# First layer of a two-layer graph network: head projections one round later, from two buffers

## The chip, the cores and the metric

The program runs on one core of one Trainium2 chip. The metric is device time in microseconds (us), the median of three runs; lower is better. Engines are named as in the profile: PE is TensorE's matmul row, PEld its weight loads, DVE is VectorE, ACT is ScalarE, POOL is GpSimd, SP is SyncE, whose queue starts plain transfers.

## The reference

Two equivariant message-passing layers over a graph of 3125 nodes and 100000 edges, in float32. Each layer is added to the node features `x`. The change touches the first layer only, whose part for one edge is this, cut to what matters:

```
msg_s = (s_n @ Ws_src)[src] + (s_n @ Ws_dst)[dst]         # and msg_v alike, 32 vectors
m1_s, m1_v = _cg_tp(msg_s, msg_v, y0, y1, w1 = rbf @ W_rbf)
a     = leaky(m1_s @ W_alpha) . alpha_dot                 # one logit per head, 4 heads
val_s = m1_s @ Ws_val ; val_v = m1_v @ Wv_val
val_v = val_v * sigmoid(val_s @ Wg) ; val_s = sigmoid(val_s)
m2_s, m2_v = _cg_tp(val_s, val_v, y0, y1, w2)             # the mixed rows
hs = m2_s @ Ws_vlin ; hv = m2_v @ Wv_vlin                 # the head projections
h  = concat(hs, hv)                                       # 160 numbers, stored for each edge
```

Later, softmax weights of `a` over the edges of a node scale `h`, and the sums over each node's edges give the layer's output. The second layer gathers rows once per edge, weighs them and sums them in the same way.

## The kernel before

The edges are cut into 392 steps of 256, two groups (`G = 2`) of 128 edges, one edge to a partition. The first layer is one loop over these steps. Each engine runs its own copy of it, `stage0(t)`, written out by hand, and executes it strictly in the written order; engines meet at counting semaphores in the dictionary `LA`. One pass of `stage0` is called a round here. The loop's body holds eight rounds; the first and the last ones are unrolled, so that a part with an offset into the past (`t + -2`) needs as many rounds more at the end (`tail`).

What one step passes through, with the line of the profile:

- POOL starts four indirect gathers (L654) of the rows of 256 edges, six steps ahead.
- DVE joins and weighs them and ends with the last product into `M` (L1532), which counts `m`. This is the end of DVE's round.
- PE turns `M` into the bank pair `TR1` (`t1`, L800, six transposes; the "first turn"). ACT copies `TR1` to `MT` (`c1`, L1126). PE projects `MT` into `E1` (`e1`, L822 and L824).
- DVE's next round but one opens with L1543 on `E1`, gates the vectors (L1574) and writes the mixed rows `M2` (last L1600), with a part done by ACT (L1149, L1154).
- PE turns `M2` into `TR2` (`t2`, L800 again; the "second turn"). ACT copies `TR2` to `MT2` (`c2`, L1126 again, the first of the two in a round).
- PE projects `MT2` into the single bank `HP` (`hm`, L847 and L849: the head projections), which counts `h`.
- DVE's `head_products` (L1610) waits for `h`, reads `HP`, and `head_values` (L1619) writes the vector half of a stored row and counts `hv`. ACT's `scalars0` (L1164) waits for `hv`, copies the scalar half from `HP` and counts `hs`. SP then stores the row (L507).
- `hm` of the following step waits for `hv` and `hs`, since `HP` is one bank; it also waits for `c2`.

In one round PE's written order is `e1` (step t-1), `t2` (t-2), `t1` (t), `factors0` (t+2, L792, the weights of a coming step), `hm` (t-2). ACT's is the second half of the weighing for t+1 (L1113, L1115), `squash` (L1137, L1138), `c2`, `c1`, `weigh2` (L1149, L1154), the first half of the weighing for t+2 (L1111 to L1115), `scalars0`. DVE's begins with L1543 and ends with L1532; L1610 stands after L1600, and L1619 third from the end.

Of the kernel before, what the change touches and what calls it, by code (L numbers as in the profile page):

```python
# [12 lines left out]
P = 128  # L13
# [4 lines left out]
G = 2  # L18
# [4 lines left out]
S = 64  # L23
# [10 lines left out]
Q = 4  # L34
NS = NCH // Q
# [115 lines left out]
def program(nc, a, out):  # L151
    ctx = ExitStack()
    with ctx:
        def sb(name, shape, dt=F32):
            return ctx.enter_context(nc.sbuf_tensor(name, shape, dt))
# [76 lines left out]
        tabf = flat2(TAB)  # L232
# [26 lines left out]
        MT = sb("MT", [P, 3, G, P])  # L259
        MT2 = sb("MT2", [P, 4, G, P])  # L260
        tr_n = MT2[:, :, :, :].rearrange("p (a b) g e -> p a (b g) e", a=2)
        ohE = sb("ohE", [P, 4, G, P])
# [123 lines left out]
        def _(sp):  # L386
# [123 lines left out]
            def sp0(t, total):  # L510
                load_places(t + 8, total)
                load_rbf(t + 5, total)
                store(t + -2, total)
            loop_steps(sp, Q, NS, False, 8, 2, sp0)

# [224 lines left out]
        def _(pe):  # L740
# [97 lines left out]
            def hm(v, total):  # L838

                if not inside(v, total):  # L840
                    return
                pe.wait_ge(LA["c2"], v.num + 1)
                if v.past(1):
                    pe.wait_ge(LA["hv"], v.num)
                    pe.wait_ge(LA["hs"], v.num)
                for g in range(G):
                    nc.tensor.matmul(HP[:, S * g:S * (g + 1)], MT2[:, 0, g, :], w_hs0[:, :], start=True, stop=True)  # L847
                    for b in range(2):
                        ins = nc.tensor.matmul(HP[:, P + P * g:P + P * (g + 1)], MT2[:, 1 + b, g, :], w_hv0[:, b, :],  # L849
                                               start=(b == 0), stop=(b == 1))  # L850
                ins.then_inc(LA["h"], 1)

            def stage0(t, total):
                e1(t + -1, total)
                t2(t + -2, total)
                t1(t, total)
                factors0(t + 2, total)
                hm(t + -2, total)
            loop_steps(pe, Q, NS, False, 2, 2, stage0)

# [178 lines left out]
        def _(act):  # L1039
# [78 lines left out]

            def copies(v, total, turned, tr, dst, sem_done, freed):
                if not inside(v, total):  # L1120
                    return
                act.wait_ge(LA[turned], v.num + 1)

                if v.past(1):
                    act.wait_ge(LA[freed], v.num)
                nc.scalar.activation(dst[:, 0:3].rearrange("p k g e -> p (k g e)"),  # L1126
                                     tr[:, 0:3 * G, :].rearrange("p a e -> p (a e)"), ACT.Copy).then_inc(LA[sem_done], 1)
# [38 lines left out]
            def stage0(t, total):  # L1166
                weigh0(t + 1, total, 1)
                squash(t + -1, total)
                copies(t + -2, total, "t2", TR2, MT2, "c2", "h")
                copies(t, total, "t1", TR1, MT, "c1", "e1")  # L1170
                weigh2(t + -1, total)
                weigh0(t + 2, total, 0)
                scalars0(t + -2, total)
            loop_steps(act, Q, NS, False, 2, 2, stage0)

# [174 lines left out]
        def _(dve):  # L1350
# [270 lines left out]
            def stage0(t, total):  # L1621
# [10 lines left out]
                mixed_rest(t + -1, total, dots)  # L1632
                up = head_products(t + -2, total)
                crosses = others0(t + 1, total, parts)
                rest_of_s0(t + 1, total, parts)
                head_values(t + -2, total, up)
                rest_of_v0(t + 1, total, parts, crosses)
            loop_steps(dve, Q, NS, False, 1, 2, stage0)
            ch.restart()

# [315 lines left out]
```

## Time and profile before

| | us |
|---|---|
| median of 3 runs | 3863.65 (3860.23 to 3863.86) |
| span of the profiled execution | 4838.8 |
| first layer's loop in it, first to last L1532 | 2942.7 |
| second layer's loop in it, first to last L1863 | 1328.9 |
| everything else in it | 567.2 |

The profiled execution is 975 us longer than the median run. Its span is all that is known of its own time: no time around the span is reported. A row of the profile's costliest groups ends with the idle time of the engine just before these instructions and with what ended it. A row of a time line gives start, duration, engine, line, operation and tiles, a count where several of one kind are merged, and in brackets the idle time before it. An end of a PE row is modelled, a start is recorded.

### The profile page before, as it was taken

How to read it: one execution, taken by the hardware profiler on the slowest of the kernel's cores; microseconds unless marked ns; L12 is line 12 of the kernel's file. 1: busy time of each engine (PE TensorE's matmuls, PEld its weight loads, DVE VectorE, ACT ScalarE, POOL GpSimd, SP SyncE). 2: the span in 40 equal slices, each digit the busy share in tenths (PEclk: the TensorE clock that was granted, in tenths of full speed). 3: DMA queues.
4: the chain of work that ended last, by engine and by line, in shares of the span. 5: the costliest groups of instructions: out<-in, count | busy, mean ns of one | idle time of the engine just before them, and what ended most of it. 6: DMA issues, size and time to landing. Idle time of an engine off the chain costs nothing. (4 is left out here: it accounts for less than half of the span.)

```text
span 4838.8 us, 96593 instructions
## 1 busy us (share of the span) xinstructions
PE 3739.1 (77%) x21340; PEld 2828.7 (58%) x21340; DVE 3611.5 (75%) x12738; ACT 3088.6 (64%) x11217; POOL 2474.0 (51%) x2474
## 2 busy tenths in 40 slices
PE   3677777777777777777777778597788888888887
PEld 3676766666676767766666667487433333333334
DVE  4677777777777777777777778788677877777875
ACT  3566666666666666666666667475666666666664
POOL 3445555555555545555555454011366666666663
PEclk7899999999999999999999999799899998998998
DMA  3222222222222222222222222798233333333333
GB/s 101 64 64 68 72 67 68 67 70 67 66 71 72 67 63 72 68 72 67 66 68 68 64 71 63 228 274 226 60 77 77 77 79 76 79 78 77 81 78 103
DMA packets 296922, 411.02 MB, mean 85 GB/s; under 512 B 98580, under 2 KB 231572, under 8 KB 296596
## 3 DMA queue, kind: packets, MB, share of 16 engines
q0 software_dynamic: 127568, 211.04, 19.0%
q1 hardware_dynamic: 169284, 199.21, 12.7%
q8 instruction: 24, 0.39, 0.0%
q14 instruction: 46, 0.38, 0.0%
HBM read 309.09 MB, written 100.94 MB: 85 GB/s over the span
## 5 line engine op out<-in xcount | busy, mean ns | idle before, releaser
L654 POOL DMA_INDIRECT ACC<-src_tab,idx x784 | 777.2, 991 | 1184.8 <-DVE M L1532 852.2
L721 POOL DMA_INDIRECT ACC<-hid_tab,idx x784 | 828.7, 1057 | 453.6 <-issue 250.7
L800 PE MATMUL TR<-ident,M 128*128 128x128 f32 x4704 | 682.7, 285 | 472.0 <-DVE M L1532 380.3
L654 POOL DMA_INDIRECT TAB<-dst_tab,idx x784 | 767.9, 980 | 261.2 <-issue 260.9
L800 PEld LDWEIGHTS TR<-ident,M 128*128 128x128 f32 x4704 | 549.0, 146 | 554.6 <-DVE M L1532 440.0
L1126 ACT ACTIVATE MT<-TR 128x768 f32<-128x768 f32 x784 | 609.5, 842 | 158.2 <-remote 135.7
L1164 ACT ACTIVATE ACC<-HP 128x128 f32<-128x128 f32 x392 | 109.2, 279 | 750.8 <-DVE ACC L1619 625.8
L1115 ACT ACTIVATE ACC<-W,ACC 128x64 f32<-128x64 f32 x2352 | 587.9, 348 | 0.0
L849 PE MATMUL HP<-w_hv,MT 128*128 128x128 f32 x3136 | 564.4, 306 | 0.0
L1309 ACT ACTIVATE ACC<-TR,y 128x128 f32<-128x128 f32 (+1 forms) x1568 | 421.9, 455 | 208.6 <-remote 100.3
L1610 DVE TENSOR_TENSOR tG<-HP,ACC 128x192 f32<-128x192 f32 x392 | 140.1, 357 | 523.1 <-remote 331.3
L824 PE MATMUL E<-w_mv,MT 128*128 128x128 f32 x3136 | 508.3, 288 | 0.0
L824 PEld LDWEIGHTS E<-w_mv,MT 128*128 128x128 f32 x3136 | 471.8, 204 | 0.0
L849 PEld LDWEIGHTS HP<-w_hv,MT 128*128 128x128 f32 x3136 | 453.9, 208 | 0.0
L999 PE MATMUL HP<-M,ohE 128*128 128x480 f32 x800 | 407.9, 636 | 48.8 <-DVE M L1863 29.3
L822 PE MATMUL E<-w_ms,MT 128*128 128x168 f32 x1568 | 383.0, 328 | 68.2 <-ACT MT L1126 62.9
L847 PE MATMUL HP<-w_hs,MT 128*128 128x64 f32 x1568 | 315.0, 286 | 153.4 <-ACT MT L1126 120.5
L999 PE MATMUL E<-M,ohE 128*128 128x480 f32 x768 | 396.6, 643 | 42.5 <-issue 23.3
L792 PE MATMUL W<-w_rbf,rbf 128*128 128x224 f32 x1568 | 405.7, 384 | 27.2 <-DMA rbf<-in_rbf_line 13.8
L847 PEld LDWEIGHTS HP<-w_hs,MT 128*128 128x128 f32 x1568 | 267.1, 208 | 259.3 <-ACT MT L1126 178.7
L1309 ACT ACTIVATE TAB<-TR,y 128x128 f32<-128x128 f32 (+1 forms) x1568 | 415.7, 430 | 0.5 <-PE TR L984 0.5
L984 PEld LDWEIGHTS TR<-w_edge,ACC 64*128 64x128 f32 x1568 | 126.3, 197 | 441.0 <-issue 196.3
(279 smaller groups left out, 8063.1 us busy)
## 6 DMA issues: line engine op xcount, KB each, us to landing
h_tab<-ACC SPq DMA_DIRECT2D x392, 160.0 KB
SC<-h_tab SPq DMA_DIRECT2D x50, 640.0 KB, 4.9
TAB<-h_tab SPq DMA_DIRECT2D x48, 640.0 KB, 5.1
ACC<-in_e64T SPq DMA_DIRECT2D x98, 256.0 KB
ACC<-src_tab,idx POOLq DMA_INDIRECT x784
TAB<-dst_tab,idx POOLq DMA_INDIRECT x784
ACC<-hid_tab,idx POOLq DMA_INDIRECT x784
agg_tab<-ACC POOLq DMA_DIRECT2D x49, 240.0 KB
```

The lines of the kernel that those rows point to most:

```text
L654: pool.indirect_dma_start(tile[:, v.slot8, g, :], None, table.ap(), bass.IndirectOffsetOnAxis(ap=idx[:, v.sslot, c:c + 1], axis=0))\
L721: pool.indirect_dma_start(gat1[:, v.slot8, g, :], None, hid_tab.ap(), bass.IndirectOffsetOnAxis(ap=idx[:, v.sslot, c:c + 1], axis=0))\
L792: ins = nc.tensor.matmul(W1[:, 224 * g:224 * (g + 1)], rbf[:, v.sslot, v.place, g, :], w_rbf[:, :], start=True, stop=True)
L800: ins = nc.tensor.transpose(to[:, b * G + g, :], Mt[:, g, lo:lo + w], ident[:, :])
L822: nc.tensor.matmul(E1[:, 0, ES * g:ES * (g + 1)], MT[:, 0, g, :], w_ms0[:, :], start=True, stop=True)
L824: ins = nc.tensor.matmul(E1[:, 1, P * g:P * (g + 1)], MT[:, 1 + b, g, :], w_mv0[:, b, :], start=(b == 0), stop=(b == 1))
L847: nc.tensor.matmul(HP[:, S * g:S * (g + 1)], MT2[:, 0, g, :], w_hs0[:, :], start=True, stop=True)
L849: ins = nc.tensor.matmul(HP[:, P + P * g:P + P * (g + 1)], MT2[:, 1 + b, g, :], w_hv0[:, b, :], start=(b == 0), stop=(b == 1))
L999: ins = nc.tensor.matmul(AG[v.sslot][:, 0:MW], ohE[:, v.slot, g, :], M[:, v.par, g, :], start=(v.place == 0 and g == 0), stop=(v.place == ...
L1115: ins = nc.scalar.activation(o[:, 160 + 64 * k:224 + 64 * k], w[:, 160:224], ACT.Copy, scale=y_at(v, g, 1 + k))
L1126: nc.scalar.activation(dst[:, 0:3].rearrange("p k g e -> p (k g e)"), tr[:, 0:3 * G, :].rearrange("p a e -> p (a e)"), ACT.Copy).then_inc( ...
L1309: ins = nc.scalar.activation(WS[v.slot][:, g, P * k:P * k + hi - lo], wg_[:, lo:hi], ACT.Copy, scale=y1[:, v.sslot, c:c + 1])
```

## The change

The head projections of step t-3 run where those of step t-2 ran, and at another place of PE's round: after the second turn and ahead of the first. Since the copy `c2` of the next step is written meanwhile, there are two buffers: `MT2` for even steps, and 768 columns of the tile `TAB` that are free in this loop for odd ones. `copies` takes the number of buffers and waits for the `h` of two steps ago where there are two. `head_products`, `head_values`, `scalars0` and the store move from t-2 to t-3, at unchanged places in their engines' rounds. The loops of PE, ACT, DVE and SP get one round more at the end.

```
+        mixed_turned = [MT2[:, 0:3], tabf[:, 2560:2560 + 3 * G * P].rearrange(...)]
...
-                store(t + -2, total)
-            loop_steps(sp, Q, NS, False, 8, 2, sp0)
+                store(t + -3, total)
+            loop_steps(sp, Q, NS, False, 8, 3, sp0)
...
-                    nc.tensor.matmul(HP[:, S * g:S * (g + 1)], MT2[:, 0, g, :], w_hs0[:, :], ...)
+                    nc.tensor.matmul(HP[:, S * g:S * (g + 1)], mixed_turned[v.par][:, 0, g, :], w_hs0[:, :], ...)
...
             def stage0(t, total):
                 e1(t + -1, total)
                 t2(t + -2, total)
+                hm(t + -3, total)
                 t1(t, total)
                 factors0(t + 2, total)
-                hm(t + -2, total)
-            loop_steps(pe, Q, NS, False, 2, 2, stage0)
+            loop_steps(pe, Q, NS, False, 2, 3, stage0)
...
-                if v.past(1):
-                    act.wait_ge(LA[freed], v.num)
+                if v.past(buffers):
+                    act.wait_ge(LA[freed], v.num + 1 - buffers)
...
-                copies(t + -2, total, "t2", TR2, MT2, "c2", "h")
-                copies(t, total, "t1", TR1, MT, "c1", "e1")
+                copies(t + -2, total, "t2", TR2, mixed_turned[t.par], "c2", "h", 2)
+                copies(t, total, "t1", TR1, MT, "c1", "e1", 1)
...
-                scalars0(t + -2, total)
+                scalars0(t + -3, total)
...
-                up = head_products(t + -2, total)
+                up = head_products(t + -3, total)
...
-                head_values(t + -2, total, up)
+                head_values(t + -3, total, up)
```

On PE, from the end of `e1` into the following round, before the change (`TR2` is the second turn, `TR1` the first, `W1` the factors, `HP` the head projections; the half for the second group of `hm` follows):

```order
L824 MATMUL E1<-w_mv0,MT 128x128 x2
L800 MATMUL TR2<-ident,M2 128x128 [waits a_c2,a_tp,a_m2a]
L800 MATMUL TR2<-ident,M2 128x128 x5
L800 MATMUL TR1<-ident,M 128x128 [waits a_c1,a_m]
L800 MATMUL TR1<-ident,M 128x128 x5
L792 MATMUL W1<-w_rbf,rbf 128x224 [waits a_ws]
L792 MATMUL W1<-w_rbf,rbf 128x224
L847 MATMUL HP<-w_hs0,MT2 128x64 [waits a_hs,a_hv,a_c2]
L849 MATMUL HP<-w_hv0,MT2 128x128 x2
```

The same place of PE after the change; line numbers are higher by one:

```order
L825 MATMUL E1<-w_mv0,MT 128x128 x2
L801 MATMUL TR2<-ident,M2 128x128 [waits a_c2,a_tp,a_m2a]
L801 MATMUL TR2<-ident,M2 128x128 x5
L848 MATMUL HP<-w_hs0,MT2 128x64 [waits a_hs,a_hv,a_c2]
L850 MATMUL HP<-w_hv0,MT2 128x128 x2
...
L801 MATMUL TR1<-ident,M 128x128 [waits a_c1,a_m]
L801 MATMUL TR1<-ident,M 128x128 x5
L793 MATMUL W1<-w_rbf,rbf 128x224 [waits a_ws]
```

The head projections moved ahead of the first turn, with all their waits, so that the first turn and the factors are now queued behind a wait for `hs` and `hv`.

On ACT, the two copies of a round before the change:

```order
L1137 ACTIVATE gate<-E1 128x64 [waits a_vg,a_t2,a_bent]
L1138 ACTIVATE M2<-E1 128x2x2x32
L1126 ACTIVATE MT2<-TR2 128x768 [waits a_h,a_t2]
L1126 ACTIVATE MT<-TR1 128x768 [waits a_e1,a_t1]
L1149 ACTIVATE M2<-M2,ACC 128x64 [waits a_sg]
```

And after it, in a round of an odd step:

```order
L1138 ACTIVATE gate<-E1 128x64 [waits a_vg,a_t2,a_bent]
L1139 ACTIVATE M2<-E1 128x2x2x32
L1127 ACTIVATE TAB<-TR2 128x768 [waits a_h,a_t2]
L1127 ACTIVATE MT<-TR1 128x768 [waits a_e1,a_t1]
L1150 ACTIVATE M2<-M2,ACC 128x64 [waits a_sg]
```

ACT's order is the same; only the target of the first copy alternates.

## Rows read from the trace of the kernel before

**Rows 1.** The profile's page: span, busy time by engine, and one costly group.

```profile
span 4838.8 us, 96593 instructions
...
PE 3739.1 (77%) x21340; PEld 2828.7 (58%) x21340; DVE 3611.5 (75%) x12738; ACT 3088.6 (64%) x11217; POOL 2474.0 (51%) x2474
...
L1610 DVE TENSOR_TENSOR tG<-HP,ACC 128x192 f32<-128x192 f32 x392 | 140.1, 357 | 523.1 <-remote 331.3
```

**Rows 2.** Busy time by stretch: length, then PE, PEld, DVE, ACT, POOL, granted clock.

```profile
88.30:3031.00 2942.70, 2243.99 (x15606) 2033.70 (x15606) 2174.91 (x8588) 1910.68 (x7020) 1538.12 (x1561) 0.93 0.25 68
3449.30:4778.20 1328.90, 1118.90 (x3308) 451.08 (x3308) 1045.03 (x3521) 870.54 (x3248) 870.87 (x826) 0.92 0.32 77
```

**Rows 3.** Lines by themselves: count, shortest, median, longest ns, first and last start.

```profile
L1532 DVE TENSOR_TENSOR M<-ACC x392: 343/351/355, 88.3 to 3031.0; 128x192 f32<-128x192 f32 x196
...
L1863 DVE TENSOR_TENSOR M<-ACC x196: 342/351/358, 3449.3 to 4772.9; 128x192 f32<-128x192 f32 x196
```

**Rows 4.** Time line of DVE in a round of the first layer without a wait.

```profile
1592.56 0.35 DVE L1532 TENSOR_TENSOR M<-ACC 128x192 f32<-128x192 f32 x1
...
1596.16 0.35 DVE L1600 TENSOR_TENSOR M<-fX 128x192 f32<-128x192 f32 x1
1596.43 0.35 DVE L1610 TENSOR_TENSOR tG<-HP,ACC 128x192 f32<-128x192 f32 x1
...
1597.57 0.35 DVE L1619 TENSOR_TENSOR ACC<-HP,tG 128x192 f32<-128x192 f32 x1
...
1598.10 0.35 DVE L1532 TENSOR_TENSOR M<-ACC 128x192 f32<-128x192 f32 x1
1598.37 0.30 DVE L1543 SCALAR_TENSOR_TENSOR la<-E,adot 128x144 f32<-128x144 f32 x1
```

**Rows 5.** Time line of PE in the same round.

```profile
1592.97 0.87 PE L800 MATMUL TR<-ident,M 128*128 128x128 f32 x6 [1.74 <-DVE M L1532]
1593.68 0.94 PE L792 MATMUL W<-w_rbf,rbf 128*128 128x224 f32 x4
1594.57 0.43 PE L847 MATMUL HP<-w_hs,MT 128*128 128x64 f32 x2
...
1595.51 0.66 PE L849 MATMUL HP<-w_hv,MT 128*128 128x128 f32 x4
1596.01 0.45 PE L822 MATMUL E<-w_ms,MT 128*128 128x168 f32 x2
...
1597.48 0.82 PE L800 MATMUL TR<-ident,M 128*128 128x128 f32 x6
```

**Rows 6.** Time line of ACT in the same round.

```profile
1592.41 0.28 ACT L1164 ACTIVATE ACC<-HP 128x128 f32<-128x128 f32 x1 [2.25 <-DVE ACC L1619]
...
1593.66 1.56 ACT L1126 ACTIVATE MT<-TR 128x768 f32<-128x768 f32 x2
1595.04 0.65 ACT L1149 ACTIVATE M<-M,ACC 128x64 f32<-128x64 f32 x2
...
1596.05 0.33 ACT L1111 ACTIVATE ACC<-W 128x128 f32<-128x128 f32 x1
...
1596.43 0.80 ACT L1115 ACTIVATE ACC<-W,ACC 128x64 f32<-128x64 f32 x3
1597.95 0.28 ACT L1164 ACTIVATE ACC<-HP 128x128 f32<-128x128 f32 x1 [0.72 <-DVE ACC L1619]
```

**Rows 7.** Time line of DVE in a round with a wait.

```profile
1519.57 0.38 DVE L1600 TENSOR_TENSOR M<-fX 128x192 f32<-128x192 f32 x1
1520.57 0.36 DVE L1610 TENSOR_TENSOR tG<-HP,ACC 128x192 f32<-128x192 f32 x1 [0.62 <-PE HP L849]
```

**Rows 8.** Time line of PE in that round: its last head projections.

```profile
1518.87 0.66 PE L849 MATMUL HP<-w_hv,MT 128*128 128x128 f32 x4
```

**Rows 9.** Time line of DVE in the second layer, L1863 alone: one short step.

```profile
3699.78 0.35 DVE L1863 TENSOR_TENSOR M<-ACC 128x192 f32<-128x192 f32 x1
...
3702.40 0.35 DVE L1863 TENSOR_TENSOR M<-ACC 128x192 f32<-128x192 f32 x1
```

More of the change, by code:

```diff
@@ L260, in program @@
         MT2 = sb("MT2", [P, 4, G, P])
+        mixed_turned = [MT2[:, 0:3], tabf[:, 2560:2560 + 3 * G * P].rearrange("p (k g e) -> p k g e", k=3, g=G)]
         tr_n = MT2[:, :, :, :].rearrange("p (a b) g e -> p a (b g) e", a=2)
@@ L846, in hm @@
                 for g in range(G):
-                    nc.tensor.matmul(HP[:, S * g:S * (g + 1)], MT2[:, 0, g, :], w_hs0[:, :], start=True, stop=True)
+                    nc.tensor.matmul(HP[:, S * g:S * (g + 1)], mixed_turned[v.par][:, 0, g, :], w_hs0[:, :], start=True, stop=True)
                     for b in range(2):
-                        ins = nc.tensor.matmul(HP[:, P + P * g:P + P * (g + 1)], MT2[:, 1 + b, g, :], w_hv0[:, b, :],
+                        ins = nc.tensor.matmul(HP[:, P + P * g:P + P * (g + 1)], mixed_turned[v.par][:, 1 + b, g, :], w_hv0[:, b, :],
                                                start=(b == 0), stop=(b == 1))
@@ L1117, in weigh0, with copies @@
                     ins.then_inc(LA["ws"], 1)
-            def copies(v, total, turned, tr, dst, sem_done, freed):
+            def copies(v, total, turned, tr, dst, sem_done, freed, buffers):
                 if not inside(v, total):
@@ L1168, in stage0 @@
                 squash(t + -1, total)
-                copies(t + -2, total, "t2", TR2, MT2, "c2", "h")
-                copies(t, total, "t1", TR1, MT, "c1", "e1")
+                copies(t + -2, total, "t2", TR2, mixed_turned[t.par], "c2", "h", 2)
+                copies(t, total, "t1", TR1, MT, "c1", "e1", 1)
                 weigh2(t + -1, total)
                 weigh0(t + 2, total, 0)
-                scalars0(t + -2, total)
-            loop_steps(act, Q, NS, False, 2, 2, stage0)
+                scalars0(t + -3, total)
+            loop_steps(act, Q, NS, False, 2, 3, stage0)
             act.wait_ge(s_flag, 1)
@@ L1632, in stage0 @@
                 mixed_rest(t + -1, total, dots)
-                up = head_products(t + -2, total)
+                up = head_products(t + -3, total)
                 crosses = others0(t + 1, total, parts)
                 rest_of_s0(t + 1, total, parts)
-                head_values(t + -2, total, up)
+                head_values(t + -3, total, up)
                 rest_of_v0(t + 1, total, parts, crosses)
-            loop_steps(dve, Q, NS, False, 1, 2, stage0)
+            loop_steps(dve, Q, NS, False, 1, 3, stage0)
             ch.restart()
```

## The prediction

> **What bounds the kernel now.** I began with the page. By busy time PE leads (77% of the span), DVE follows (75%), and the group that the change is aimed at stands among the costliest: before its 392 instructions of L1610 DVE sat idle for 523.1 us, most of it until something that PE released [rows 1]. That is 523.1 / 392 = 1.33 us a round, and it is the largest sum that the change can be thought to win.
>
> Next I split the span. From the first L1532 to the last lie 2942.7 us and 391 rounds, 7.53 us each; DVE is busy for 2174.9 of them, or 5.56 us a round [rows 2, 3]. The second layer's loop takes 1328.9 us for 392 steps, 391 intervals of 3.40 us (L1863 stands in two forms of 196 each) [rows 2, 3]. All else is 4838.8 - 2942.7 - 1328.9 = 567.2 us [rows 1, 2].
>
> Then I looked for a round without idle time. In one such round DVE goes from one L1532 to the next in 1598.10 - 1592.56 = 5.54 us, with no wait in it: L1610 starts 0.27 after L1600, which is simply the pitch of these instructions [rows 4]. So 5.54 us is what DVE's instructions of a round take back to back, and no change of PE's order alone gets below it. In that round the head projections end by the model at 1595.51 + 0.66 = 1596.17, and L1610 starts at 1596.43 [rows 4, 5]: the reader is to see that `h` is in time there, by 0.26 us.
>
> A round with the wait looks the same on PE: its last head projections end by the model at 1518.87 + 0.66 = 1519.53, and L1600 starts at 1519.57, so that L1610 could follow at 1519.84. It starts at 1520.57, 1.04 us after the modelled end [rows 7, 8]. So the 1.33 us are not a place in PE's order that is too late. They are lateness between the recorded start of these matmuls and the moment at which DVE sees them done.
>
> Does this lateness exist outside the profile? The profiled execution is 4838.8 - 3863.65 = 975 us longer than the median. The shortest step of the second layer is 3702.40 - 3699.78 = 2.62 us, a pitch that DVE can't beat either if this is its bare work, and its busy time there, 1045.0 / 391 = 2.67, says so [rows 2, 9]. If the second layer ran at 2.62 (1024 us) and all else took its profiled 567, the median run would leave 3863.65 - 567.2 - 1024 = 2272 us for the first loop, 5.81 a round. So at most 5.81 - 5.54 = 0.27 us of idle time is left in a round of the median run, if the rest of the kernel isn't faster than in the profile; that is 106 us, not 523. Any slower step of the second layer makes it less: at 2.8 us the first loop would have 5.63. I take the median run to be close to the round without a wait, and make the sum from that round.
>
> **The change part by part.** All times are those of the round of [rows 4 to 6], which hangs on the profiled execution's own clock; what they give is a difference per round that I add to the median.
>
> Head projections ahead of the first turn. They wait for `hs`, since `HP` stays one bank. L1164 ends at 1592.41 + 0.28 = 1592.69 [rows 6]; from an end to PE's start lies 0.06 (L1532 ends at 1592.91, L800 starts at 1592.97) [rows 4, 5]. So they start at 1592.75, before M is ready at 1592.91 but only by 0.16, and PE is held for 1596.01 - 1594.57 = 1.44 [rows 5]. The idle gap of PE that the move seems to fill is thus not there for it. The first turn starts at 1594.19 in place of 1592.97, 1.22 later, and the factors at 1594.90 in place of 1593.68.
>
> Who waits for the turn: ACT's second copy. The turn's 0.87 ends at 1595.06 [rows 5], and with 0.06 the copy starts at 1595.12. Today the two copies fill ACT from 1593.66 to 1595.04, 0.69 each, so the second starts at 1594.35 [rows 6]. It moves by 0.77, and ACT's work behind it with it: the copy to 1595.81, L1149 to L1154 for 1596.05 - 1595.04 = 1.01 to 1596.82, the first half of the weighing for 0.97 (L1111 at 1596.05 to the end of three L1115 at a pitch of some 0.20 from 1596.43) to 1597.79. L1164 has its input when L1619 ends, 1597.92, and starts at 1597.95 [rows 4, 6]. So 0.16 of ACT's idle 0.72 is left, and nothing moves on. The factors are ready near 1595.85, before L1111 needs them at 1596.82.
>
> Who waits for the copy: `e1`. The copy lasts 1593.66 + 1.56 - 1594.35 = 0.87 and ends at 1595.99; with 0.06 `e1` starts at 1596.05. Today it starts at 1596.01, behind the head projections [rows 5, 6]. So it moves by 0.04. It is issued by 1597.48, its matmuls end some 0.16 after that, and L1543 needs them at 1598.37 [rows 4, 5]: 0.7 us are left.
>
> Head products. `h` comes near 1594.35 for a need at 1596.43: the margin grows from 0.26 to 2.1 us. This is the gain of the change, and in a round without lateness it buys nothing. In the sum: 0 us a round.
>
> The second buffer and the looser wait of `copies` cost nothing: the same copy with another address. SP's store waits for the `hv` and `hs` of the same round as before, so the loads of places and factors that are queued behind it keep their time. POOL's gathers wait for `m` alone, and M's time doesn't move.
>
> One round more at the end. The last step's projections must wait for the read of `HP` by the step before, and run by themselves: about their own length more, 1596.17 - 1594.57 = 1.6 us [rows 5].
>
> Sum: 392 x 0 + 1.6 us. With the median, 3863.65 + 1.6 = 3865.
>
> **A rule against the change.** PE's head projections stay bound to L1164, which reads `HP` until 1592.69, 0.22 us before M is ready [rows 4, 6]. The Trainium skill, in "Perfetto Trace Analysis", section "Matmuls", says that independent groups of matmuls should rotate through different PSUM banks, so that reading one out overlaps the next group's matmuls; the change doubles only the buffer in SBUF. By that rule, with a second bank, they could start when the second turn is issued; here that would save a tenth of a microsecond of PE, for which nothing waits, so the sum would be the same.
>
> **Rivals.**
> - Lateness outside the profile (faster). If the 0.27 us a round that the budget leaves are all waits of L1610, and the margin of 2.1 us removes them, the time is 3863.65 - 106 + 2 = 3760. If half of them are, 3812. For it speaks that L1610 owns most of the idle time of DVE in the profile; against it that the same lateness then falls on the first turn, now queued behind twelve matmuls, where ACT has 0.16 us to spare, and that any slowness of the second layer eats the budget. I take 3820 as its middle.
> - The Trainium skill ("Perfetto Trace Analysis", section "Summary: the profiler window per engine type") says that a matmul's end in the profile is an estimate and the way of its semaphore isn't in it. By that rule the whole 1.04 us would be PE's own and stand in every run. The budget contradicts it: 391 rounds of 7.53 with 1024 and 567 make 4535, not 3864.
> - The first turn late (slower). The 0.16 us on ACT are the tightest place of the new order. They decide: a turn that DVE, or here ACT, sees more than 0.16 us after the modelled end pushes L1164, then the second half of the weighing, then L1506 of DVE, and then `hs` and the next head projections, a circle. At 0.23 late in every round that is 0.07 x 391 = 27 us: 3892. Today the turn comes after an idle gap of PE; then it comes after 12 matmuls without one.
> - It doesn't help the wait at all (`h` still late): in the round above that needs lateness of 2.1 us, which would be larger than the 1.04 of [rows 7, 8]. I give it no time of its own; it would give no change.
>
> **How the numbers follow.** No change: 0.50, at 3865, with its own range from 3858 to 3872. Faster by lateness removed: 0.30, at 3820. Slower by the turn: 0.20, at 3892. About 0.2%, some 8 us, is what a measurement of this kernel tells from no change. For 8 in 10 the range has to take in the weaker two thirds of the faster case and most of the slower one: 3815 to 3892.
>
> **What would show it.** In the profile after, idle time before L1610 (now one line lower) should fall from 523 us to below 50; that of the first head projection should be ended by L1164, not by a copy; L1164's own idle time should shrink; M's waiters, the turns, should be ended by PE's own queue. L1543 should take part of the wait that L1610 loses, since PE's lateness stays, so the profiled span falls by less than 523. Wrong would be: a first loop in which L1506 waits for L1115, which would mean that the turn is late on ACT; or a median that falls with the profiled span, which would mean that lateness isn't the profile's.

## The result, and the profile after

The changed kernel takes 3873.36 us (median of 10 runs, 3871.49 to 3879.12); the kernel before, run beside it, 3864.04 (10 runs). The ratio is 1.0024, 95% interval 1.0016 to 1.0032. So the change costs some 9 us, just past the 0.2% that the prediction called the limit of what can be told.

The execution behind [rows 1 to 9] was a disturbed one, 975 us above the median of its kernel; the kernel before was therefore profiled once more (first experiment, span 3863.7), and all comparisons below use that profile. The lines of the changed kernel are one higher than those of the kernel before.

From the page of the changed kernel, the lines that answer to [rows 1], and the group of ACT's copies:

```profile
span 3872.4 us, 96687 instructions
...
PE 3499.0 (90%) x21340; PEld 2646.1 (68%) x21340; DVE 3558.4 (92%) x12738; ACT 3096.6 (80%) x11217; POOL 2476.2 (64%) x2474
...
L1127 ACT ACTIVATE MT<-TR 128x768 f32<-128x768 f32 x588 | 485.6, 826 | 210.8 <-PE TR L801 210.8
```

DVE's busy time is that of [rows 1] less 53 us, in a span that is 966 us shorter: DVE is the engine that bounds the kernel, at 92%, not PE.

Busy time by stretch, columns as in [rows 2]: the first layer's loop and the second layer's, in the kernel before profiled again, then in the changed kernel.

```profile
88.90:2291.80 2202.90, 2100.11 (x15606) 1871.14 (x15606) 2130.95 (x8589) 1886.25 (x7020) 1580.03 (x1562) 1.00 0.34 90
2709.00:3803.80 1094.80, 1031.03 (x3308) 419.91 (x3308) 1037.41 (x3521) 862.33 (x3252) 851.95 (x827) 1.00 0.39 94
```

```profile
88.40:2299.60 2211.20, 2091.88 (x15594) 1879.93 (x15594) 2129.68 (x8587) 1927.36 (x7019) 1564.67 (x1562) 1.00 0.34 90
2722.00:3811.80 1089.80, 1029.24 (x3308) 419.48 (x3308) 1036.97 (x3521) 862.27 (x3251) 847.26 (x827) 1.00 0.39 94
```

The loss is in the first layer's loop: 2211.2 - 2202.9 = 8.3 us over 391 rounds, with DVE's busy time the same. A round takes 2202.9 / 391 = 5.634 us before and 5.655 after. The second layer's 5 us in the other direction are no effect of the change; the kernel with the two buffers alone (below) shows 1089.7 there too. Over all profiles of this document but that of [rows 1 to 9] this loop, which no edit touches, takes 1088 to 1098 us. So a few microseconds between two medians need not come from the first loop, and below the loop's own length and its rounds decide.

Groups of the first loop from 150 to 2250 us (count, busy us, mean ns, idle time before it and what ended it), kernel before and then changed kernel:

```profile
L1610 DVE TENSOR_TENSOR tG<-HP,ACC 128x192 f32<-128x192 f32 x373 | 130.3, 349 | 0.0
...
L1506 DVE TENSOR_TENSOR M<-ACC 128x192 f32<-128x192 f32 x373 | 133.9, 359 | 14.8 <-ACT ACC L1115 14.6 <-DVE svy L1549 0.2
L1574 DVE TENSOR_TENSOR V<-gate,vals 128x192 f32<-128x192 f32 x373 | 133.7, 359 | 49.7
...
L1164 ACT ACTIVATE ACC<-HP 128x128 f32<-128x128 f32 x373 | 103.6, 278 | 286.7 <-DVE ACC L1619 286.0 <-issue 0.8
```

```profile
L1611 DVE TENSOR_TENSOR tG<-HP,ACC 128x192 f32<-128x192 f32 x372 | 129.3, 347 | 0.0
...
L1507 DVE TENSOR_TENSOR M<-ACC 128x192 f32<-128x192 f32 x371 | 133.0, 359 | 18.6 <-ACT ACC L1116 18.6
L1575 DVE TENSOR_TENSOR V<-gate,vals 128x192 f32<-128x192 f32 x371 | 133.5, 360 | 54.7 <-DVE vals L1557 11.4
...
L1165 ACT ACTIVATE ACC<-HP 128x128 f32<-128x128 f32 x372 | 103.3, 278 | 56.4 <-DVE ACC L1620 26.6 <-issue 10.7
...
L848 PE MATMUL HP<-w_hs,MT 128*128 128x64 f32 x744 | 137.5, 267 | 42.1 <-ACT ACC L1165 31.6
```

("issue" is time in which an engine waited for nothing that the profile shows.)

Three things are to be seen. The wait that the change was aimed at, 523 us in [rows 1], is 0.0 here in the kernel before: there was nothing to win. ACT's slack before the copy of the head's scalars went from 286.7 to 56.4 us, 0.77 to 0.15 a round. And two DVE rows grew by 4 to 5 us each, L1507 and L1575. Neither is the head's.

An ordinary round of the changed kernel, as time lines (DVE, ACT, PE):

```profile
965.03 0.35 DVE L1533 TENSOR_TENSOR M<-ACC 128x192 f32<-128x192 f32 x1
...
970.57 0.35 DVE L1533 TENSOR_TENSOR M<-ACC 128x192 f32<-128x192 f32 x1
```

```profile
967.57 0.81 ACT L1127 ACTIVATE MT<-TR 128x768 f32<-128x768 f32 x1 [0.58 <-PE TR L801]
...
970.42 0.28 ACT L1165 ACTIVATE ACC<-HP 128x128 f32<-128x128 f32 x1
```

```profile
966.72 0.82 PE L801 MATMUL TR<-ident,M 128*128 128x128 f32 x6
...
968.43 0.55 PE L823 MATMUL E<-w_ms,MT 128*128 128x168 f32 x2
```

It takes 970.57 - 965.03 = 5.54 us, the same as [rows 4]. Against M's start, ACT's second copy has moved from 1.79 [rows 4, 6] to 2.54 us, while L1165 (5.39) has not moved and `e1`'s matmuls (3.40, before 3.45) hardly have.

**Where the 8 us are.** The loop's body is eight rounds long, and it makes 47 passes. Sorting the rounds by their place in the body, means over 44 passes, six of the eight agree within 0.02 us. The first is 5.973 us before and 6.068 after, the seventh 5.629 and 5.690. That is 0.095 + 0.061 us a pass, x 47 = 7.3 us of the 8.3.

The first round of a pass, kernel before: ACT around its loop's branch, and DVE.

```profile
944.25 0.28 ACT L1164 ACTIVATE ACC<-HP 128x128 f32<-128x128 f32 x1 [0.72 <-DVE ACC L1619]
944.77 0.34 ACT L1113 ACTIVATE ACC<-W,ACC 128x96 f32<-128x96 f32 x1 [0.25 <-issue]
```

```profile
943.87 0.35 DVE L1619 TENSOR_TENSOR ACC<-HP,tG 128x192 f32<-128x192 f32 x1
...
945.28 0.35 DVE L1549 TENSOR_TENSOR svy<-E,ACC 128x192 f32<-128x192 f32 x1
945.95 0.36 DVE L1506 TENSOR_TENSOR M<-ACC 128x192 f32<-128x192 f32 x1 [0.32 <-ACT ACC L1115]
```

The same place in the changed kernel:

```profile
947.81 0.28 ACT L1165 ACTIVATE ACC<-HP 128x128 f32<-128x128 f32 x1 [0.20 <-DVE ACC L1620]
948.34 0.34 ACT L1114 ACTIVATE ACC<-W,ACC 128x96 f32<-128x96 f32 x1 [0.25 <-issue]
```

```profile
947.35 0.35 DVE L1620 TENSOR_TENSOR ACC<-HP,tG 128x192 f32<-128x192 f32 x1
...
948.76 0.34 DVE L1550 TENSOR_TENSOR svy<-E,ACC 128x192 f32<-128x192 f32 x1
949.51 0.36 DVE L1507 TENSOR_TENSOR M<-ACC 128x192 f32<-128x192 f32 x1 [0.41 <-ACT ACC L1116]
```

Both kernels stop here. ACT copies the head's scalars, branches back, and only then weighs the second group for the product on which DVE waits: from L1549 to L1506 it takes 0.67 us, against 0.27 in an ordinary round. In the changed kernel it is 0.75. The difference arises one step earlier: L1164 starts 0.03 us behind the end of L1619 (944.25 against 944.22), L1165 0.11 behind the end of L1620 (947.81 against 947.70). From there on both run alike (0.52 and 0.53 to the weighing). The order of ACT's instructions at the end of the body, of before and of after, shows why (`hv` counts the head values, `st0` and `st1` the stores out of a slot, one of the four buffers that SP stores rows from):

```
403 L1164 ACTIVATE ACC<-HP 128x2x64 [waits a_st1,a_hv]
404 L338 REGISTER_ALU
405 L338 COMPARE_AND_BRANCH
```

```
402 L1164 REGISTER_ALU [waits a_hv]
403 L1165 ACTIVATE ACC<-HP 128x2x64 [waits a_st0]
404 L339 REGISTER_ALU
405 L339 COMPARE_AND_BRANCH
```

The copy also waits for its slot to be stored, against a count that is worked out in a register when it changes. In program order that arithmetic stands behind the wait for the head values. The traces show it by the copy's delay behind `hv` (counted from the semaphore's increment, 0.01 us after the end of L1619): 0.02 us in six rounds of the body, 0.11 and 0.12 in two. With steps two rounds back these two are the first and the seventh; with steps three back, the first and the last, ahead of the branch.

The stop in the seventh round: DVE in the kernel before, then in the changed one.

```profile
978.99 0.35 DVE L1549 TENSOR_TENSOR svy<-E,ACC 128x192 f32<-128x192 f32 x1
979.32 0.36 DVE L1506 TENSOR_TENSOR M<-ACC 128x192 f32<-128x192 f32 x1
979.59 0.35 DVE L1556 TENSOR_TENSOR vals<-E,svy 128x192 f32<-128x192 f32 x1
980.08 0.36 DVE L1574 TENSOR_TENSOR V<-gate,vals 128x192 f32<-128x192 f32 x1
```

```profile
982.81 0.35 DVE L1507 TENSOR_TENSOR M<-ACC 128x192 f32<-128x192 f32 x1
983.07 0.35 DVE L1557 TENSOR_TENSOR vals<-E,svy 128x192 f32<-128x192 f32 x1
983.67 0.36 DVE L1575 TENSOR_TENSOR V<-gate,vals 128x192 f32<-128x192 f32 x1 [0.24 <-DVE vals L1557]
```

Before, L1506 came 0.33 us behind L1549 where 0.27 is the pitch; after, that pitch is kept, and L1575 comes 0.60 behind L1557 where 0.48 is the pitch. The stop is in every pass at the same instruction, 0.06 and 0.11 us long in the mean, and nothing that either row waits for comes in that time. Why it changed its row was not settled.

### The profile page after: what moved, and what is told of

Same layout as the page of the kernel before. It is cut to its first block and busy times, and to the rows that moved or that the text cites. A ratio compares the mean times of both kernels' runs of the same rounds, so it can differ in the third digit from the quotient of the medians.

```text
span 3872.4 us, 96687 instructions
## 1 busy us (share of the span) xinstructions
PE 3499.0 (90%) x21340; PEld 2646.1 (68%) x21340; DVE 3558.4 (92%) x12738; ACT 3096.6 (80%) x11217; POOL 2476.2 (64%) x2474
## 5 line engine op out<-in xcount | busy, mean ns | idle before, releaser
L1127 ACT ACTIVATE MT<-TR 128x768 f32<-128x768 f32 x588 | 485.6, 826 | 210.8 <-PE TR L801 210.8
L801 PE MATMUL TR<-ident,M 128*128 128x128 f32 x4704 | 642.5, 273 | 5.7 <-DVE M L1533 4.4
L793 PE MATMUL W<-w_rbf,rbf 128*128 128x224 f32 x1568 | 364.2, 355 | 15.9 <-DMA rbf<-in_rbf_line 13.7
L823 PEld LDWEIGHTS E<-w_ms,MT 128*128 128x128 f32 x1568 | 236.2, 190 | 203.2 <-ACT MT L1127 168.2
L1000 PE MATMUL E<-M,ohE 128*128 128x480 f32 x768 | 359.0, 590 | 13.5 <-DVE M L1864 12.7
L985 PE MATMUL TR<-w_edge,ACC 64*128 64x224 f32 x1568 | 256.4, 404 | 33.6 <-ACT TAB L1310 31.0
L793 PEld LDWEIGHTS W<-w_rbf,rbf 128*128 128x128 f32 x1568 | 268.1, 192 | 16.8 <-issue 13.8
L1114 ACT ACTIVATE ACC<-W,ACC 128x96 f32<-128x96 f32 x784 | 262.2, 334 | 11.7 <-issue 11.6
L850 PE MATMUL HP<-w_hv,TAB 128*128 128x128 f32 x1568 | 261.0, 289 | 0.0
L850 PE MATMUL HP<-w_hv,MT 128*128 128x128 f32 x1568 | 260.0, 288 | 0.0
```

Source lines behind the costliest of these rows:

```text
L793: ins = nc.tensor.matmul(W1[:, 224 * g:224 * (g + 1)], rbf[:, v.sslot, v.place, g, :], w_rbf[:, :], start=True, stop=True)
L801: ins = nc.tensor.transpose(to[:, b * G + g, :], Mt[:, g, lo:lo + w], ident[:, :])
L823: nc.tensor.matmul(E1[:, 0, ES * g:ES * (g + 1)], MT[:, 0, g, :], w_ms0[:, :], start=True, stop=True)
L850: ins = nc.tensor.matmul(HP[:, P + P * g:P + P * (g + 1)], mixed_turned[v.par][:, 1 + b, g, :], w_hv0[:, b, :], start=(b == 0), stop=(b == 1))
L985: ins = nc.tensor.matmul(Wr[v.par][:, g, 0:224], hid[hg, v.qslot, P * v.quad_place:P * (v.quad_place + 1)], w_edge1[hg, :], start=True, st ...
L1000: ins = nc.tensor.matmul(AG[v.sslot][:, 0:MW], ohE[:, v.slot, g, :], M[:, v.par, g, :], start=(v.place == 0 and g == 0), stop=(v.place == ...
```

## The experiments

Ratios are to the kernel before in the same session, with 95% intervals. A diff is against the kernel that its heading names, against the changed kernel where it names none. "Stop 1" is the mean excess of L1549 to L1506 in the body's first round over the pitch of 0.267 us (0.400 before, 0.483 after); "stop 2" the excess in the seventh (0.062 at L1506 before, 0.112 at L1575 after). Where expectations count 49 passes, the loop makes 47.

**1. The kernel before, again.** No edit.

> The kernel before, unchanged, for a second trace and for the size of what a comparison with itself gives. Theory of the prediction (a round is DVE's 5.54 us, lateness of matmuls belongs to the first profiled execution): if this profile is taken without that lateness, its span is within 10 us of 3864, the first loop has 5.60 to 5.65 us a round, and idle time before L1610 is under 40 us. Rival (the wait for the head projections is real): span above 4000, or L1610 still idle for over 100 us. The ratio to the kernel before is 1.000 within 0.002 by both.

3866.39 us, ratio 1.0001 (0.9991 to 1.0011). Its profile is the one used above.

**2. The head projections at the end of TensorE's round.**

```diff
                 t2(t + -2, total)
-                hm(t + -3, total)
                 t1(t, total)
                 factors0(t + 2, total)
+                hm(t + -3, total)
```

> The changed kernel with one part undone: the head projections of step t-3 stand at the end of TensorE's round again (after the factors), the two buffers and the later head values stay. If the 9 us that the change costs come from the place (first turn and factors 1.2 us later, ScalarE's second copy behind them), this has the time of the kernel before, 3862 to 3867, and ScalarE's wait for the turn before its second copy is gone. If they come from the two buffers or from the extra round, it stays at 3871 to 3875.

3876.69 us, ratio 1.0025 (1.0016 to 1.0035), with the same two stops (0.483 and 0.113). Its first loop:

```profile
88.60:2299.30 2210.70, 2009.48 (x15594) 1899.35 (x15594) 2129.59 (x8586) 1882.91 (x7018) 1563.42 (x1562) 1.00 0.33 90
```

The place between the turns is not the cause: with the old place the loss is the same.

**3. The slot's wait ahead of the head values' wait.**

```diff
-                act.wait_ge(LA["hv"], v.num + 1)
                 if v.past(4):
                     act.wait_ge(LA["st"][v.slot], v.slot_round(16, 4) - 16)
+                act.wait_ge(LA["hv"], v.num + 1)
```

> The changed kernel with one difference: ScalarE's copy of the head's scalars waits for the store's slot first and for VectorE's head values second, where it was the other way round, so that the register arithmetic of the slot's wait no longer stands between the head values and the copy. In the trace of the changed kernel VectorE loses its time in two rounds of the eight of the loop's body: in the first it waits 0.483 us more than the row's floor before the round's first product (0.400 in the kernel before), in the seventh 0.112 before the gated vectors (0.062 before, at the product). Theory 1, the slot's wait: with steps moved one round later the round whose copy has that arithmetic (copy 0.107 us behind the head values, not 0.023) is the last of the body, where ScalarE still has its branch and the weighing in front of VectorE's product. Then the first figure falls from 0.483 to 0.40 and the time by 0.083 us x 49 bodies = 4 us, to 3869. Rival, the two buffers or the place of the head projections: no change, 3873, and the figure stays at 0.483.

3879.63 us, ratio 1.0029 (1.0017 to 1.0040): a miss. The copy still begins 0.092 us behind the head values in the last round (0.107 in the changed kernel), since the wait for these is now an instruction of its own; stop 1 goes only to 0.467, and the loop takes 2210.7 us. The edit did not do what it was meant to do, so it says nothing against the cause; the seventh run does it properly.

**4. The later round alone**, one buffer, the head projections first in TensorE's round.

```diff
-                copies(t + -2, total, "t2", TR2, mixed_turned[t.par], "c2", "h", 2)
+                copies(t + -2, total, "t2", TR2, MT2, "c2", "h", 1)
...
+                hm(t + -3, total)
                 e1(t + -1, total)
                 t2(t + -2, total)
-                hm(t + -3, total)
```

> The later round alone: one buffer as in the kernel before, the head projections of three rounds back at the very start of TensorE's round, which is where they stood in the order before (end of the round two back); only the steps behind them, on ScalarE and VectorE, are one round later. Theory 1 (the later round moves the slot's wait and the place in the program, the buffers and the place do nothing): 3873, the same two figures as in the changed kernel, 0.48 and 0.11 us. Rival (two buffers, or the place): as the kernel before, 3865, with 0.40 and 0.06.

5665.0 us, ratio 1.465 (1.463 to 1.467): neither. From 400 to 2000 us, 156 rounds, PE and DVE:

```profile
L848 PE MATMUL HP<-w_hs,MT 128*128 128x64 f32 x626 | 167.7, 367 | 550.0 <-ACT ACC L1165 550.0
...
L1544 DVE SCALAR_TENSOR_TENSOR la<-E,adot 128x144 f32<-128x144 f32 x156 | 48.0, 308 | 716.4 <-PE E L825 716.4
```

`HP` is one bank. A projection at the start of PE's round has to wait until ACT has read the one before it, which now happens at the end of the same round one back, and all of PE's round stands behind: PE waits 550.0 / 156 = 3.5 us a round, and DVE 716.4 / 156 = 4.6 for `e1`. The step that follows can't go later without the projections going later too; the two halves of the change don't come apart in this way.

**5. Three increments of an unused semaphore ahead of VectorE's loop**, which move its instructions by three places.

```diff
+            for _ in range(3):
+                dve.sem_inc(s_passed, 1)
             loop_steps(dve, Q, NS, False, 1, 3, stage0)
```

> The changed kernel with three more increments of an unused semaphore on VectorE ahead of its first loop, run once; they shift VectorE's instructions of the loop by three places in the program. Theory 2: the stop in the seventh round belongs to a place in VectorE's instruction stream (some 0.15 us between the end of the wait in front and the instruction, with nothing outstanding); it stood in front of the product in the kernel before, of the gated vectors in the changed one, about two places on. Then it returns to the product, 0.06 us in place of 0.11, 0.05 x 49 = 2.5 us off the time, 3871, and the first round's 0.483 stays. Rival, a real wait of that step for ScalarE or TensorE: it stays at the gated vectors with 0.11, 3873.

3876.5 us, ratio 1.0020 (1.0011 to 1.0029): the time can't tell it from the changed kernel, the rows can. The group of L1575, and the first loop:

```profile
L1575 DVE TENSOR_TENSOR V<-gate,vals 128x192 f32<-128x192 f32 x372 | 134.1, 360 | 49.5
```

```profile
88.70:2294.20 2205.50, 2093.50 (x15593) 1882.30 (x15594) 2129.94 (x8586) 1923.58 (x7019) 1565.19 (x1561) 1.00 0.34 90
```

Stop 2 is gone from L1575, where the idle time is again that of the kernel before, and it does not come back at L1507, as I had expected; the loop is 5.7 us shorter in this execution. Three instructions that do nothing took the stop away, so it belongs to the place in the program and not to a step.

**6. ScalarE's second weighing one round earlier, in the changed kernel.**

```diff
-                weigh0(t + 1, total, 1)
                 squash(t + -1, total)
...
                 weigh0(t + 2, total, 0)
+                weigh0(t + 2, total, 1)
                 scalars0(t + -3, total)
```

> The changed kernel with ScalarE's weighing of the second group moved from the start of its round to the end of the round before it, ahead of the head's scalars. If VectorE's stop in the first round of the body is the weights' lateness behind ScalarE's branch, it goes, 0.4 to 0.48 us x 49 = 20 to 24 us, to 3850 to 3854; if the later copy of the head's scalars holds the head projections and with them the first turn, some of it comes back in each round (0.02 us a round is 8 us): 3858 to 3866. If the stop is the loop's branch on VectorE itself, no change, 3873.

4109.71 us, ratio 1.0627 (1.0612 to 1.0641). From 150 to 2250 us, 336 rounds, PE, ACT and DVE:

```profile
L848 PE MATMUL HP<-w_hs,MT 128*128 128x64 f32 x672 | 124.2, 267 | 122.9 <-ACT ACC L1165 122.9
```

```profile
L1127 ACT ACTIVATE MT<-TR 128x768 f32<-128x768 f32 x505 | 424.2, 840 | 480.3 <-PE TR L801 480.3
```

```profile
L1544 DVE SCALAR_TENSOR_TENSOR la<-E,adot 128x144 f32<-128x144 f32 x336 | 103.5, 308 | 133.1 <-PE E L825 133.1
```

This is a circle like the prediction's of the late first turn: the projections wait for ACT's copy of the head's scalars (the row is that of even steps; odd ones wait another 117.1 us), ACT's second copy waits for the turn behind the projections (480.3 / 336 = 1.43 us a round, 0.53 in the changed kernel), `e1` for the copy, DVE for `e1` (0.40), and ACT's next work for DVE. The prediction had it close on L1506; it closes on `e1` and L1544. The changed kernel is one weighing away from it.

**7. The slot's wait half a round earlier, and the three increments.**

```diff
+            def slot_free(v, total):
+                if inside(v, total) and v.past(4):
+                    act.wait_ge(LA["st"][v.slot], v.slot_round(16, 4) - 16)
...
                 act.wait_ge(LA["hv"], v.num + 1)
-                if v.past(4):
-                    act.wait_ge(LA["st"][v.slot], v.slot_round(16, 4) - 16)
...
+                slot_free(t + -3, total)
                 weigh0(t + 2, total, 0)
                 scalars0(t + -3, total)
```

The increments are those of the fifth run.

> The changed kernel with both stops treated: ScalarE waits for the store's slot (and does its register arithmetic) ahead of the weighing of the first group, half a round before the head values, so that the copy of the head's scalars waits for these alone; and VectorE has the three unused increments ahead of its loop. Waiting for the slot just ahead of the head values had brought the stop in the body's first round from 0.483 only to 0.467 us, since the copy still began 0.092 us behind them. Theory 1: here the copy begins 0.023 behind them in the body's last round, the stop falls to 0.40, the one in the seventh round is gone by the increments, together (0.083 + 0.11) us x 47 bodies = 9 us: 3864, the ratio to the kernel before 0.999 to 1.001. Rival (the loss is in every round, in the buffers or in the place): 3870 to 3873, ratio 1.0015 or more.

3869.61 us, ratio 1.0010 (1.0001 to 1.0019). L1507 (here L1510), and the first loop:

```profile
L1510 DVE TENSOR_TENSOR M<-ACC 128x192 f32<-128x192 f32 x373 | 132.8, 356 | 14.6 <-ACT ACC L1120 14.6
```

```profile
88.70:2288.50 2199.80, 2092.13 (x15594) 1880.70 (x15594) 2128.20 (x8586) 1929.83 (x7019) 1578.42 (x1561) 1.00 0.33 90
```

Stop 1 is 0.395 us, stop 2 is gone, and the loop, at 2199.8, is 3.1 us shorter than that of the kernel before: the two stops are the whole loss of the loop. The 0.1% that is left lies outside it: in the profiles 3870.5 - 2199.8 = 1670.7 us, against 3863.7 - 2202.9 = 1660.8 in the kernel before. Of these 9.9 us the longer end of the layer (below) is 2.6; the rest was not settled.

**8. ScalarE's second weighing one round earlier, in the kernel before.** The diff of the sixth run, with two rounds back.

> The kernel before with ScalarE's weighing of the second group moved to the end of the round before, ahead of the head's scalars. In the changed kernel this cost 6%, with the head projections waiting for ScalarE's copy of the head's scalars and the first turn behind them. If that chain was its cause, it isn't there in the kernel before, whose head projections stand at the end of TensorE's round, and what stays is the stop in the body's first round that goes, 0.40 us x 47 = 19 us: 3846, at the least no loss. If ScalarE's order alone costs it (its sigmoids and second-turn copy come earlier, the head's scalars later, and the head projections of the next round wait for them too), 3900 to 4100.

3840.12 us, ratio 0.9934 (0.9920 to 0.9947).

```profile
L1506 DVE TENSOR_TENSOR M<-ACC 128x192 f32<-128x192 f32 x376 | 132.7, 353 | 0.2 <-DVE svy L1549 0.2
```

```profile
89.10:2272.30 2183.20, 1995.09 (x15606) 1872.71 (x15606) 2126.02 (x8589) 1919.41 (x7020) 1576.43 (x1562) 1.00 0.33 91
```

Stop 1 is gone, 19.7 us of the loop with it, 0.42 a pass. This beats both kernels. Here the projections stand at the end of PE's round, and no circle closes; the eleventh run tests whether that is the reason.

**9. A body of sixteen rounds on ScalarE and VectorE, in the kernel before.**

```diff
+            end = 2 + (sups - 4 - sups % 2) // body * body
-            with eng.Fori(2, end, 2) as base:
-                for u in range(2 * q):
+            with eng.Fori(2, end, body) as base:
+                for u in range(body * q):
...
-            loop_steps(dve, Q, NS, False, 1, 2, stage0)
+            loop_steps(dve, Q, NS, False, 1, 2, stage0, 4)
```

> The kernel before with a body of sixteen rounds in place of eight on ScalarE and VectorE in the first layer (23 passes in place of 47; the other engines as they were). If the stop in the body's first round is the passage from one pass to the next on ScalarE (branch and register arithmetic in front of the weighing), half of them go: 24 x 0.40 us = 9.6 us, to 3856. The stop of 0.06 us in the seventh round: if it belongs to a place in the instruction stream, it appears at other places or once or twice in sixteen rounds; if it belongs to a step, in the seventh and the fifteenth. Rival: the stop comes with the work of every eighth round (stores, row gathers) and stays: 3866.

3933.86 us, ratio 1.0181 (1.0167 to 1.0195): a miss by sign. ACT at the passage, then DVE:

```profile
968.14 0.34 ACT L1113 ACTIVATE ACC<-W,ACC 128x96 f32<-128x96 f32 x1 [2.49 <-issue]
```

```profile
967.90 0.31 DVE L1543 SCALAR_TENSOR_TENSOR la<-E,adot 128x144 f32<-128x144 f32 x1 [2.02 <-remote]
969.32 0.36 DVE L1506 TENSOR_TENSOR M<-ACC 128x192 f32<-128x192 f32 x1 [0.45 <-ACT ACC L1115]
```

There are half as many passages, and each is 2.5 us long on ACT in place of 0.25, with nothing outstanding; DVE stands for 2.0 us as well, ahead of L1543, and the first round of a pass takes 8.99 us in the mean. The stop does belong to the passage, as was expected, but with the longer body it is longer. The expectation's other question is answered too: the seventh of the sixteen rounds has a stop at L1506, 0.30 us long, and the fifteenth has none. Once in sixteen rounds is what a place in the instruction stream gives; a step would give two.

**10. The two buffers alone, in the kernel before.**

```diff
-                copies(t + -2, total, "t2", TR2, MT2, "c2", "h")
+                copies(t + -2, total, "t2", TR2, mixed_turned[t.par], "c2", "h", 2)
```

The pair of buffers, `copies` and the operands of `hm` are those of the change.

> The kernel before with the two buffers of turned mixed rows alone: the head projections stay two rounds back at the end of TensorE's round, the copy of the second turn waits for the head projections of two rounds ago. Theory 1: the buffers do nothing, 3865 within 0.1% of the kernel before, 0.40 and 0.06 us in the two rounds. Rival (the second buffer's place, in the table's array, or the longer prologue of waits): 3870 or more.

3863.38 us, ratio 1.0000 (0.9991 to 1.0009); stops 0.395 and 0.056. The buffers do nothing.

**11. The earlier weighing with the head projections at the end of TensorE's round, in the changed kernel.** The diffs of the second and the sixth run together.

> The changed kernel with the weighing of the second group at the end of ScalarE's round before, as in the run that cost 6%, but with the head projections, still of three rounds back and from two buffers, at the end of TensorE's round. Theory: the 6% came from the place between the turns, where the projections wait for ScalarE's later copy of the head's scalars and the first turn, ScalarE's copy of it and the gates wait in line. At the end of the round nothing of a round waits behind them: the stop in the body's first round is gone, as in the kernel before with the same edit (3840), plus the extra round: 3841 to 3846, ratio to the kernel before 0.993 to 0.996. Rival: the later copy of the head's scalars itself holds the loop once the head values are a round later: 3900 to 4100 again.

3851.53 us, ratio 0.9965 (0.9953 to 0.9977). The 6% need the place: with the projections last the same ACT order gains. It is 5 us above what was expected. Its loop takes 2187.5 us, 4.3 more than that of the eighth run, of which 2.6 are stop 2 (0.113 against 0.057 us a pass).

**12. Four increments ahead of VectorE's loop, in the kernel of the eighth run.**

> The kernel before with the weighing moved, which gave 3840, and with four unused increments ahead of VectorE's first loop, run once, to shift its instructions in the program. The stop of 0.057 us in the body's seventh round stays there with the weighing moved; if it belongs to the place in the instruction stream it goes, as it did with three increments in the changed kernel: 0.057 x 47 = 2.7 us, to 3837, or, if a neighbouring instruction takes it up in full, no change, 3840. This would be the fastest of all kernels here.

3850.02 us, ratio 0.9962 (0.9949 to 0.9976). Stop 2 is gone from L1506 and comes up nowhere else, but the time is no better than the 3840 of the eighth run; the loop takes 2183.2 us in both profiles.

```profile
88.80:2272.00 2183.20, 1993.99 (x15606) 1871.49 (x15606) 2125.95 (x8589) 1923.24 (x7020) 1566.87 (x1561) 1.00 0.34 91
```

The session is not the reason: the kernel before took 3863.64 us beside the eighth run and 3864.02 beside this one. The increments move every later instruction of VectorE too, but the spans of the two profiles, 3844.8 and 3841.3, are only 3.5 us apart. What the 10 us are was not settled.

## Why the prediction came out as it did

The forecast was 3865 with a range from 3815 to 3892, and "no change" as the likeliest case, from 3858 to 3872. The time, 3873.36, is 8 us above the forecast, in the wide range and just outside that of "no change". The range was that wide for two rivals, lateness removed and the late first turn, and neither came about; that it holds the time is in part luck. The sum forecast 1.6 us, and 9.3 were measured.

- **Nothing to win: right.** The step that read [rows 7, 8] against [rows 4, 5], called the 1.33 us a round lateness of that execution and made the sum from the round without a wait, held. The budget allowed at most 0.27 us of idle time in a round, and 5.63 us a round at a second-layer step of 2.8; measured are 2202.9 / 391 = 5.634 and 1094.8 / 391 = 2.80. L1610 has no idle time at all, so the rival "lateness outside the profile" falls. The 1.04 us of [rows 7, 8] were not in every run either, so the time of 4535 falls too. That rival had been set beside what the Trainium skill ("Perfetto Trace Analysis", section "Summary: the profiler window per engine type") says, that a matmul's end is an estimate and its semaphore's way is hidden; no run here contradicts the page itself.
- **The local chain: right to some hundredths.** Second copy 0.77 later: 0.75. ACT's slack 0.72 to 0.16: 0.77 to 0.15 a round. `e1` 0.04 later: 0.05 earlier. The wait before the first projection ended by L1164 (now L1165; 31.6 of 42.1 us in the row of L848), L1610's idle time below 50: both so. L1543 was to take part of the wait; it has none, since there is no lateness.
- **The buffers and the store's wait "cost nothing": half right.** The tenth run shows the buffers at nothing. But the sentence on the store looked at SP alone, and the term was put at nothing. The wait for its slot stands in ACT's copy of the head's scalars too, with register arithmetic behind the head values, and the move by one round put it in the last round of the body, where DVE waits for ACT: 0.095 us x 47 = 4.5 us, which the seventh run takes away.
- **"0 us a round": the step that failed.** It took one clean round for all 392. The body's rounds aren't alike: the first is 0.4 us longer already before, and [rows 4 to 6] show a round that has neither stop. The sum should have had a term for each place in the body; the row `REGISTER_ALU [waits a_hv]` ahead of the branch could be read from the order beforehand. The longer stop in the seventh round, 0.061 x 47 = 2.9 us, could not.
- **One round more: mis-sized.** 1.6 us forecast. From the last M to the last head values, kernel before and changed kernel:

```profile
2291.70 0.35 DVE L1532 TENSOR_TENSOR M<-ACC 128x192 f32<-128x192 f32 x1
...
2303.71 0.36 DVE L1619 TENSOR_TENSOR ACC<-HP,tG 128x192 f32<-128x192 f32 x1
```

```profile
2299.49 0.35 DVE L1533 TENSOR_TENSOR M<-ACC 128x192 f32<-128x192 f32 x1
...
2314.98 0.36 DVE L1620 TENSOR_TENSOR ACC<-HP,tG 128x192 f32<-128x192 f32 x1
```

  That is 12.01 and 15.49, 3.5 us more; with the projections at the end of PE's round (second run) it was 13.44, 1.4 us more, so the 1.6 held only for the old place. With 8.3 in the loop the two terms make 11.8, a little more than the 9.3 between the medians; the second layer's loop was 5.0 shorter in the changed kernel's profile.
- **The late first turn** didn't come later than computed: ACT keeps 0.15 us a round. The sixth run shows that a circle behind it is real. A second bank for `HP` would spare PE at most the 31.6 us that it waits for L1165 in that row; DVE doesn't wait for these. The Trainium skill ("Perfetto Trace Analysis", section "Matmuls") advises to rotate independent groups of matmuls through different PSUM banks. In the sixth kernel that could matter; no run here shows it.
- L1506 waiting for L1115 was named as the sign of a late turn. It waits 18.6 us, and waited 14.8 before: the sign was read wrongly ahead of time, since it stood in the kernel before for another reason. The profiled span was to fall by less than 523 us; it fell by 966, since the whole first execution was long.

## What to carry to other kernels

Where a loop's body holds several rounds, sort the rounds by their place in it before costing a move: register arithmetic, the branch and slot waits are not the same in each, and a step moved by one round takes its own along, here into the gap in front of the branch. A wait in a profiled execution is worth something only if the median leaves room for it; first subtract. And what the bounding engine waits for right behind another engine's branch belongs ahead of that branch (24 us of the median here, 19.7 of them in the loop), if nothing waits in line behind the work that this delays: in the sixth run something did, and the same move cost 6%.

## What the runs showed of the hardware

- **The passage of a loop took longer with a longer body.** ACT's body of 286 recorded instructions goes back in 0.25 us, one of 558 in 2.5 (two lengths, the longer in one run). The Trainium skill, "Runtime: NRT & Kernel Launch", section "Instruction fetch mechanics", states that most engines hold 512 instructions, refilled in blocks of 256, and that a taken branch to a target outside has to fetch it first. The two bodies lie on either side of 512, so the trace agrees; that the time is a fetch is not shown by itself.
- **A stop of 0.06 to 0.11 us at a fixed place of DVE's program**, once in a body of some 282 recorded instructions, which goes away when three or four empty instructions are put ahead of the loop (fifth and twelfth run). The Trainium skill, in the same section, calls the crossing of a block mostly hidden. That the stop is such a crossing no run here shows: moved on by so few instructions, it came up at no neighbouring row.
- **A wait costs more when another instruction takes it.** ACT's copy starts 0.023 us after the head values' semaphore if it waits for it itself, 0.107 if a register instruction takes the wait and 0.092 if a separate wait does (means over 44 passes). Where ACT has slack, 0.77 us a round in the kernel before, DVE doesn't see this; in front of the branch it was half of the result.
